# Projections and transposes on two groups of 64 rows, an order of steps per engine, and three biases moved, in an attention and gate kernel

### What does this kernel compute?

```python
xn = layernorm(x)                                  # (4, 512, 256)
q, k, v = split(xn @ Wqkv.T + bqkv)                # 16 heads of 16
q, k = rope(q), rope(k)
att = softmax(where(causal, q @ k.T / sqrt(16), -inf))
s = (att @ v) @ Wo.T + bo
g = silu(einsum('btd,rde->bte', xn, factors) / sqrt(8) + bias)   # rank 8, summed over r
out = x + s * g
```

### What was edited?

- `project_qk`, `project_vg` and (for batches 0 to 2) `project_o` compute two banks together. Each 128-row product becomes two 64-row products. A first pass (`begin_*`) multiplies rows 0 to 63 into the first bank and rows 64 to 127 into the second; a second pass swaps the row groups. The number of matmuls doubles, each with 64 rows and the same columns.
- The transposes of o, of the row maxima, and most of those of x and y, are done as two transposes of 64 rows each into two neighbouring banks. The engines that read them read both banks, with blocks of 64 columns side by side.
- Each engine has its own written order, and each step's bank comes from a table. Every pair has two neighbouring banks, so a reduction of row maxima is always one instruction over both.
- The q and k bias is added by ScalarE on the way out of PSUM for all units but the first; VectorE then multiplies by the cosine in one instruction, GpSimd by the sine.
- The v bias is no longer added to v. It is multiplied with Wo once (`bias_o`) and added to the output bias.
- The factors' first half is loaded ahead of the weights of q and k and summed first; warm-up matmuls drop from 24 to 13 and from 5 to 2.

```diff
-WARM_UP = 24
-KEEP_WARM = 5
+WARM_UP = 13
+KEEP_WARM = 2
+ORDERS = {
+    "tensor": """
+    sum_factors 0 0, turn_x 0 0-1, keep_warm 0 0, begin_qk 0 0, project_qk 0 1, begin_qk 0 2, sum_factors 0 1,
+    project_qk 0 3, begin_vg 0 0, begin_vg 0 2, project_vg 0 1, project_vg 0 3, turn_x 1 0, maxima 0 0,
...
+FIRST_BANKS = (
...
+BY_SCALAR = tuple((b, u) for b in range(B) for u in range(UNITS) if (b, u) != (0, 0))
...
+            load_factors(sp, 0)
             raw = wqk.rearrange("(k p) n -> p k n", p=P)
...
+        def half_products(pe, banks, turn, operands):
+            last = []
+            for n, at in enumerate(operands):
+                last = []
+                for which, (bank, (lhs, rhs, columns)) in enumerate(zip(banks, at)):
+                    rows = side(which + turn)
+                    last.append(pe.matmul(bank[:, columns], lhs[rows], rhs[rows], start=(turn == 0 and n == 0),
+                                          stop=(turn == 1 and n == len(operands) - 1)))
+            return last
...
+        def turn_tiles(pe, banks, tiles, column):
+            for tile, at in zip(tiles, column):
+                for n, bank in enumerate(banks):
+                    mm = pe.transpose(bank[0:math.prod(tile.shape[1:]), at * ROWS:(at + 1) * ROWS], tile[side(n)],
+                                      ident[side(n), side(n)])
+            return mm
...
-                    for n, (k, (a, m)) in enumerate(products):
-                        mm = pe.matmul(ps[:, :], wqk_sb[:, a, k, i * P:(i + 1) * P], xnT[:, m, k, :],
-                                       start=(n == 0), stop=(n == len(products) - 1))
-                    mm.then_inc(done_pe[kind], 1)
+                    first_turn_done(pe, half_products(pe, both_banks(("project_qk", b, i)), 0,
+                                                      qk_operands(b, i, products)), ("project_qk", b, i))
+                elif kind == "project_qk" and i % 2:
+                    pe.wait_ge(s_halves, halved_at[(kind, b, i - 1)])
+                    for mm in half_products(pe, both_banks((kind, b, i - 1)), 1, qk_operands(b, i - 1, products)):
+                        mm.then_inc(done_pe[kind], 1)
...
-                    for t in range(QT):
-                        mm = pe.transpose(ps[:, t * P:(t + 1) * P], oT[:, t * P:(t + 1) * P], ident[:])
-                    mm.then_inc(done_pe[kind], 1)
+                    wait_two_banks(pe, step)
+                    turn_tiles(pe, both_banks(step), [oT[:, t * P:(t + 1) * P] for t in range(QT)], range(QT)
+                               ).then_inc(done_pe[kind], 1)
...
+                elif kind == "by_cos":
+                    dve.wait_ge(*qk_taken(b, 2 * i + 1))
+                    dve.tensor_tensor(rotated[i], biased[i], cos_t[:].unsqueeze(1).broadcast_to([P, 2, T]), ALU.mult
+                                      ).then_inc(s_by_cos, 1)
...
+                    eng.tensor_tensor(by_sin[:], biased[i], sin_t[:].unsqueeze(1).broadcast_to([P, 2, T]), ALU.mult
+                                      ).then_inc(s_by_sin, 1)
...
+                    act.activation(biased[i // 2][:, i % 2, :], ps[:, :], ACT.Identity, bias=bqk_sb[:, i:i + 1], scale=1.0
+                                   ).then_inc(s_biased, 1)
...
-                        last = pool.tensor_tensor(v, v, bias_v.unsqueeze(1).broadcast_to([P, QT, H // 2, HD]), ALU.add)
```

More of the change, by code:

```diff
@@ L1 @@
+import math
 from contextlib import ExitStack
@@ L193 @@
[L193 to L198, removed]
@@ L206, in plan @@
[L206 to L218, removed]
@@ new lines, in in_halves, with turned_by_side, steps_of @@
+def in_halves(kind, b):
+    return kind in BEGUN and (kind != "project_o" or b < B - 1)
+def turned_by_side(kind, b):
+    return kind in TURNED and (kind, b) not in (("turn_x", 0), ("turn_y", B - 1))
+def steps_of(text):
+    order, joined = [], {}
+    for entry in text.split(","):
+        both = entry.split("+")
+        for word in both:
+            kind, b, numbers = word.split()
+            first, _, last = numbers.partition("-")
+            by = 2 if kind == "maxima" or kind == "scores" and len(both) == 2 else 1
+            order += [(kind, int(b), i) for i in range(int(first), int(last or first) + 1, by)]
+        if len(both) == 2:
+            joined[order[-2]] = order[-1]
+    return order, joined
@@ new lines, with banks_for @@
+RING_KINDS = ("turn_x", "bias_o", "sum_factors", "project_qk", "project_vg", "maxima", "first_shift", "shift",
+              "scores", "values", "turn_o", "turn_y", "project_o", "end_values", "end_turn_o", "end_turn_y")
+PAIRED = ("maxima", "scores")
+def banks_for(step):
+    kind, b, i = step
+    if kind in BEGUN.values():
+        (of,) = (name for name in BEGUN if BEGUN[name] == kind)
+        return [(of, b, n) for n in range(i, i + (2 if in_halves(of, b) else 1))]
+    if kind in ON_TWO_BANKS:
+        return [step, step + (1,)]
+    if turned_by_side(kind, b) or kind in PAIRED:
+        return [(kind, b, i), (kind, b, i + 1)]
+    return [step] if kind in RING_KINDS and kind not in BEGUN and step != ("end_values", B - 1, 2) else []
@@ new lines, in block_kernel @@
+def block_kernel(nc, x, wqk, bqk, wv, wo, factors, bias_rows, cos, sin, bv, out):
+    orders = {engine: steps_of(text)[0] for engine, text in ORDERS.items()}
+    joined = steps_of(ORDERS["tensor"])[1]
+    orders["tensor"] = [step for step in orders["tensor"] if step[0] not in PAIRED or step[2] % 2 == 0]
+    pairs_done = set(joined.values())
+    named = {step for order in orders.values() for step in order}
+    named |= {(kind, b, i + 1) for kind, b, i in orders["tensor"] if kind in PAIRED}
+    nth = {}
+    for step in sorted(named):
+        nth[step] = 1 + sum(other[0] == step[0] for other in nth)
+    projected = sorted(step[1:] for step in named if step[0] == "project_qk")
+    bank_of, before_in_bank, held = {}, {}, {}
+    firsts = iter("".join(FIRST_BANKS))
+    for step in orders["tensor"]:
+        for n, entry in enumerate(banks_for(step)):
+            bank = int(next(firsts)) if n == 0 else bank + 1
+            bank_of[entry], before_in_bank[entry], held[bank] = bank, held.get(bank), entry
@@ L370, in ring_bank, with qk_taken, left_by, wait_bank @@
         def ring_bank(step):
-            return ring_ps[ring_place[step] % BANKS]
-        def wait_bank(pe, step):
-            n = ring_place[step] - BANKS
-            if n >= 0:
-                before = ring_order[n]
-                pe.wait_ge(taken[before[0]], nth[before])
-        def wait_two_banks(pe, step):
-            second = step[:2] + (step[2] + 1,)
-            n, m = ring_place[step] - BANKS, ring_place[second] - BANKS
-            if n < 0 or ring_order[n][0] != ring_order[m][0]:
-                wait_bank(pe, step)
-            wait_bank(pe, second)
+            return ring_ps[bank_of[step]]
+        def qk_taken(b, i):
+            by_scalar = (b, i // 2) in BY_SCALAR
+            before = projected[:projected.index((b, i)) + 1]
+            return (s_biased if by_scalar else taken["project_qk"],
+                    sum(((old_b, old_i // 2) in BY_SCALAR) == by_scalar for old_b, old_i in before))
+        def left_by(entry):
+            kind, b, i = entry[:3]
+            if kind == "project_qk":
+                return qk_taken(b, i)
+            return taken[kind], nth[(kind, b, KC - 1 if turned_by_side(kind, b) else i)]
+        def wait_bank(pe, entry):
+            if before_in_bank[entry]:
+                pe.wait_ge(*left_by(before_in_bank[entry]))
+        def wait_two_banks(pe, step):
+            entries = banks_for((BEGUN.get(step[0], step[0]),) + step[1:])
+            found = [left_by(before_in_bank[entry]) for entry in entries if before_in_bank[entry]]
+            if len(found) == 2 and found[0][0] is found[1][0]:
+                found = [(found[0][0], max(found[0][1], found[1][1]))]
+            for semaphore, value in found:
+                pe.wait_ge(semaphore, value)
+        def two_banks(step):
+            return ring[:, bank_of[step]:bank_of[step] + 2, :]
+        def turned(banks, i):
+            return banks.rearrange("p o (n t q) -> p n t o q", n=KC, q=ROWS)[:, i]
+        def halved(banks):
+            return banks[:, :, 0:T // SIDES].rearrange("p o (t q) -> p t o q", q=ROWS)
+        def by_side(columns):
+            return columns.rearrange("p (t o q) -> p t o q", o=SIDES, q=ROWS)
         block = ctx.enter_context(nc.Block())
@@ L445, in _ @@
             sp.dma_start(bias_sb[:], bias_rows).then_inc(s_bias, 16)
-            for kind, b, i in steps:
+            sp.dma_start(bias_v[:], bv).then_inc(s_bias, 16)
+            for kind, b, i in orders["sync"]:
                 if kind == "load":
@@ L568, in _ @@
                 pe.matmul(ring_ps[BANKS - 1][:, :], ident_bf[:], warm, start=True, stop=True)
-            for step in steps:
+            for step in orders["tensor"]:
                 kind, b, i = step
```

(98 more changed lines are left out.)

410 lines of the change are left out of this document (234 added, 176 removed).

### What does the profiler show before the change?

The page is one execution under the profiler, slowest core; times in us unless marked ns, Lnnn a source line. Parts: engine busy times, 40 slices in busy tenths (PEclk is TensorE's granted clock), DMA queues, the critical chain, the costliest instruction groups (busy, mean ns, idle before and its releaser), DMA issues.

```text
span 221.5 us, 5568 instructions
## 1 busy us (share of the span) xinstructions
PE 209.9 (95%) x2193; PEld 141.4 (64%) x2193; DVE 165.8 (75%) x271; ACT 137.1 (62%) x268; POOL 112.8 (51%) x104
## 2 busy tenths in 40 slices
PE   6999998988999999999999999999999999999992
PEld 2478866656657556676875576658757565585571
DVE  7469659969999896976995779769965996832053
ACT  2242280295766584985447996992269568969940
POOL 7783969793480610450679500442770029249902
PEclk9999999999999999999999999999999999999997
DMA  5995815216100440161045400026145000002002
GB/s 174 350 357 187 191 65 198 73 57 202 37 0 9 154 133 1 37 205 53 4 143 186 156 3 6 3 76 205 60 153 182 0 9 3 3 9 95 3 0 95
DMA packets 15789, 21.46 MB, mean 97 GB/s; under 512 B 2068, under 2 KB 9236, under 8 KB 15764
## 3 DMA queue, kind: packets, MB, share of 16 engines
q1 hardware_dynamic: 15248, 20.06, 27.4%
q0 software_dynamic: 192, 0.52, 1.0%
q10 hardware_dynamic: 324, 0.52, 0.7%
HBM read 6.16 MB, written 2.10 MB: 37 GB/s over the span
## 4 chain that ended last, share of the span: by engine, by line
PE 70%; DVE 19%; POOL 3%; issue 3%; ACT 2%; DMA 1%; ACTq 0%; DVEq 0%; POOLq 0%
PE ring_ps L482 15%; DVE rowmax L830 12%; PE ring_ps L548 10%; PE ring_ps L519 9%; PE ring_ps L605 8%; PE ring_ps L624 6%; PE ring_ps L492 5%; PE ring_ps L500 5%; PE ring_ps L568 4%; PE ring_ps L674 3%; PE ring_ps L640 2%; DVE rowmax L837 2%; PE ring_ps L679 1%; DMA stack_k<-parts 1%; DVE by_sin L805 1%
## 5 line engine op out<-in xcount | busy, mean ns | idle before, releaser
L830 DVE TENSOR_REDUCE rowmax<-ring_ps 128x2 f32<-128x768 f32 (+3 forms) x100 | 85.7, 906 | 16.2 <-PE ring_ps L500 15.8
L942 ACT ACTIVATE probs<-ring_ps 128x512 f32<-128x512 f32 x160 | 83.6, 611 | 22.3 <-PE ring_ps L500 11.1
L519 PE MATMUL ring_ps<-stack_k,stack_q 62*128 62x512 f32 (+3 forms) x256 | 37.0, 354 | 2.6 <-DVE rowmax L830 1.5
L482 PE MATMUL ring_ps<-probs,vaug 128*17 128x256 f32 (+3 forms) x528 | 37.8, 426 | 0.0
L548 PE MATMUL ring_ps<-stack_q,stack_k 64*128 64x128 f32 (+3 forms) x256 | 36.3, 353 | 0.8 <-DVE rowmax L830 0.4
L500 PE MATMUL ring_ps<-ident_bf,masks 64*128 64x128 bf16 (+1 forms) x640 | 36.4, 210 | 0.0
L712 POOL TENSOR_TENSOR parts<-parts 128x1024 fp32r<-128x1024 f32 x7 | 16.7, 2382 | 26.8 <-ACT parts L913 26.8
L519 PEld LDWEIGHTS ring_ps<-stack_k,stack_q 62*128 62x128 f32 x256 | 20.9, 186 | 12.1 <-issue 5.5
L482 PEld LDWEIGHTS ring_ps<-probs,vaug 128*17 128x17 f32 x528 | 13.9, 97 | 20.8 <-issue 15.8
L548 PEld LDWEIGHTS ring_ps<-stack_q,stack_k 64*128 64x128 f32 x256 | 20.7, 186 | 8.1 <-issue 5.7
L624 PE MATMUL ring_ps<-wvg_sb,xnT 128*128 128x512 f32 x96 | 25.1, 405 | 0.0
(11 more groups left out here) (95 smaller groups left out, 279.3 us busy)
## 6 DMA issues: line engine op xcount, KB each, us to landing
stack_q<-parts SPq DMA_DIRECT2D x48, 128.0 KB, 2.6
stack_k<-parts SPq DMA_DIRECT2D x42, 128.0 KB, 2.6
probs<-factors SPq DMA_DIRECT2D x2, 1024.0 KB, 9.0
out<-result SPq DMA_DIRECT2D x8, 256.0 KB, 2.1
xbuf<-x SPq DMA_DIRECT2D x3, 512.0 KB, 8.3
xbuf<-x SPq DMA_DIRECT2D x2, 256.0 KB, 2.9
probs<-wqk SPq DMA_DIRECT2D x2, 256.0 KB, 4.4
stack_k<-parts POOLq DMA_DIRECT2D x4, 128.0 KB, 3.6
```

Source lines behind the costliest of these rows:

```text
L482: mm = pe.matmul(ps[32 * s:32 * s + HD + 1, first:end], vaug[:, b % 2, j, h, :], probs[:, slot, col + first - j * P:col + end - j * P], st ...
L519: pe.matmul(ps[:, col:col + (tile + 1) * P], qk[b % 2][0][rows, h // SIDES, tile * P:(tile + 1) * P], qk[b % 2][1][rows, h // SIDES, 0:(ti ...
L830: taking = dve.tensor_reduce(of_both, keys, AX_X, ALU.max)
L942: act.activation(probs[:, chunk % PROB_SLOTS, :], ps[:, :], ACT.Exp, scale=float(HD) ** -0.5).then_inc(taken[kind], 1)
```

### How fast was the old version?

| | |
|---|---|
| time, median of three runs | 222.69 us (222.26 to 223.56) |
| span of the profiled execution (first to last instruction) | 221.5 us |
| TensorE busy | 209.9 us, 95% |
| VectorE busy | 165.8 us, 75% |
| ScalarE busy | 137.1 us, 62% |
| GpSimd busy | 112.8 us, 51% |
| chain that ended last | TensorE 70%, VectorE 19%, GpSimd 3% |
| granted TensorE clock, mean | 0.994 of full speed |

### Faster or slower?

Slower: a run takes 2.3% more time than it did.

The changed kernel takes 227.96 us (median of four runs, 226.73 to 230.93) where the kernel before takes 222.47 us (four runs, 222.15 to 223.56). The ratio is 1.0226, 95% interval 1.0168 to 1.0285: slower by some 2%, where 206 us was forecast. The ratio leaves out the run of 230.93 us, which fell into the chip's slower state.

A forecast was written before the change was run, and what follows sets the result against it. TensorE was taken to set the pace. Transposes 7 us, projections 4.6 and about 6, start 1 and biases 1 to 2 sum to about 20 us; with some lost to fixed orders and longer rotation, 206 us was forecast, 198 to 215.

The forecast's parts named there:

- time taken out of matmuls comes back nearly whole: TensorE, busy for 95% of the span and 70% of the chain of waits, sets the pace, so matmul savings shorten the run.
- Transposes: 148 transposes (shifts, turns of o, most of x and y) on two row groups with half the columns: 7 us saved.
- Projections: Pairs on two row groups replace full-row matmuls: 4.6 us from pace, about 6 us from the vanished change of mode.
- Start: Half the factor sums run before x is ready, but first maxima still wait for the stacked keys' transfer: 1 us saved.
- Biases: Of VectorE's 23.7 us on bias with cosine and sine, 12 us freed, worth 1 to 2 us where TensorE awaits maxima.
- The way to slower that was named: Row groups miss the quick pace, pairs cost 0.33 us; projections lose 16 us, transposes save 7: 232 us (chance slower 0.09).

### Why was the prediction wrong?

**The main cause.** The kernel before is paced by TensorE, and the changed one is not: the time that TensorE saved, it now waits. Behind the first maxima its busy time fell by about 8 us (from 181.4 to 173.3 us), and its idle time rose by 11 (9.0 to 20.2 us). The largest part of the rise is waiting for one of the eight PSUM banks that serve all steps: the waits of scores and row-maximum products for a bank that ScalarE or VectorE had not emptied grew from 2.5 to 9.8 us. The change lets transposes and projections hold two banks at once, ScalarE and VectorE empty them in a new order, and GpSimd rotates longer; how much each of these adds in the changed kernel is not shown. For the first of them the kernel before shows the direction. When projections and the transposes of o and of the row maxima each kept a second bank from other steps, with nothing else altered, it became 10 us slower (233.1 us), though that holds more banks than the change, where two projections share two. The row-group transposes of o and of the row maxima alone saved TensorE 2.8 us of busy time and made that kernel 4.5 us slower (227.8 us).

"Mind PSUM pressure: TensorE tiling speeds up compute but not PSUM evacuation", says the Trainium skill, page "Trainium Kernel Development and Optimization", section "Best Practices". The runs agree: with the exponentials and the row maxima cut to half their columns, which shortens how long these two readers hold a bank, the changed kernel gained 11.5 us and the kernel before 7.1.

**The step that failed: time taken out of matmuls comes back nearly whole.** It was read from TensorE's 95% and from its 70% of the chain of waits that ended last. Both were true of the kernel before: with exponentials and row maxima cut to half their columns, its TensorE idled for 0.9 us in 174. But a high busy share only says that the others keep up with that pace. VectorE was already at 75% and filled 19.75 of the 20 us from 50 to 70 us. With less work TensorE reached the next bank before ScalarE or VectorE had emptied it. No single engine is the new limit: TensorE, ScalarE and VectorE have 33%, 18% and 13% of the chain, and in a run of the changed kernel with ScalarE's exponentials halved, waits for these went and waits for VectorE's row maxima rose from 1.5 to 6.7 us.

**The saving itself was also counted too high.** Transposes and projections were put at 17.6 us. TensorE's busy time behind the first maxima fell by some 11 us where the clock stayed up: to 170.7 us, in a run of the changed kernel with dummy matmuls whose own time is left out here, from 181.4.

**Transposes: right.** Seven us were forecast from half the columns. A turn of o holds TensorE for 0.22 us instead of 0.42, and all transposes together are busy for 17.6 us instead of 25.6.

**Projections: about half.** Of the 10.6 us counted, 4.6 were for a quicker pace of 64-row pairs, and it nearly came: twelve 64-row matmuls take 1.47 us instead of 1.56 for six full ones. The other 6 us were for 64-row scores that would start 0.09 us sooner behind some 65 transposes and projections, once these no longer use all rows. That came behind projections (some 25 places in the trace, about 2 us) but not behind the new transposes, where a pair of 512 columns still took 0.31 to 0.34 us. The reading behind it, that 0.33 us is the price of coming from full-row work, was incomplete: behind the 64-row mask matmuls the first pair takes 0.32 us in the kernel before, too, and 0.31 to 0.34 us in the changed one.

**Start: wrong sign.** A gain of 1 us was counted for summing half of the factors early; the first maxima came 0.3 us later. With 13 warm-up matmuls in place of 24, TensorE idles for 2.5 us before the factors arrive. All five profiled kernels with this start had a stretch at half clock (0.50) before 41 us, and in the kernel before and its two variants that changed only banks or readers there was none. In the changed kernel it lay behind the first maxima. The run with dummy matmuls at two early waits had it ahead of them and took 191.1 us from there on, against 193.5 in the changed kernel and 190.4 in the kernel before; up to 1.4 of the 191.1 us are dummies that ran behind a wait. So the half clock costs 2.4 to 3.8 us, most or all of the 3.4 us of longer span, and otherwise the added waits and what the row groups saved cancel within 1 us. No run kept the clock up throughout, so 223 to 225 us for that is an estimate from these spans.

**Biases: wrong.** Twelve us of VectorE were to come free, with room on ScalarE and GpSimd. It was 8 us, since the cosine products took 1.8 us each on average, up to 3.3 us beside a product on GpSimd, and 1.22 us without one. And room was no measure: the moved bias alone made the kernel before 15 us slower (238.6 us). A product that VectorE took out of its bank now passes through three engines that work in order, and in that run VectorE stood for 12.1 us waiting for ScalarE's copies. In the changed kernel's order that wait is 1.1 us.

**The way to slower that was named did not happen.** It was feared that each pair of 64-row matmuls in a projection would take 0.33 us; they take 0.245 us a pair (1.47 us for six).

**What stays open.** Bias, transposes and projections, each alone in the old order, cost 15, 4.5 and 16 us, far more together than the whole change, and each of the three profiles has a stretch at half clock. So the new order and bank table seem to win back most of it, but no run had them without the rest, and the shares of bias and banks in the changed kernel were not separated: putting the bias back on VectorE within the new order gave 244.4 us, at a mean granted clock of 0.946, which says only that the order doesn't stand that.

### What carries over to other kernels?

Before making the busiest engine faster, ask what it will wait for next: shorten its neighbours in a test kernel, and see whether it has gaps with less work of its own. A product that is split over two row groups here fills two banks at a time, and with the transposes alone the banks cost more (4.5 us slower) than the matmuls gave (2.8 us less busy); count the time that each step holds a bank, from its first matmul to its reader's end. A change of one part is not priced by its own work where every engine runs a fixed order.

### What did the runs show of the hardware?

When VectorE and GpSimd each multiply two tensors from SBUF at the same time, the one that begins second loses about the time that the first still needs. At 48.6 us VectorE began first and took its usual 1.23 us, and GpSimd's product took 3.43 us instead of 2.39. At 152 us GpSimd began first and took 2.39 us, and VectorE's product took 3.32 us instead of 1.22 (start us, us):

```profile
48.58 1.23 DVE L986 TENSOR_TENSOR parts<-parts,cos_t 128x1024 f32<-128x1024 f32 x1 [0.17 <-ACT parts L1099]
...
101.84 1.22 DVE L986 TENSOR_TENSOR parts<-parts,cos_t 128x1024 f32<-128x1024 f32 x1
...
152.17 3.32 DVE L986 TENSOR_TENSOR parts<-parts,cos_t 128x1024 f32<-128x1024 f32 x1
```
```profile
48.63 3.43 POOL L866 TENSOR_TENSOR by_sin<-parts,sin_t 128x1024 f32<-128x1024 f32 x1 [5.77 <-ACT parts L1099]
...
152.01 2.39 POOL L866 TENSOR_TENSOR by_sin<-parts,sin_t 128x1024 f32<-128x1024 f32 x1 [0.25 <-ACT parts L1099]
```

It need not be the same tile: GpSimd's product of gate and normalised x took 3.43 us beside a cosine product at 139.8 us, and 2.38 us at 66.3 us.

The Trainium skill, page "GPSIMD Engine Reference", section "Specifications", says that GpSimd's interfaces to SBUF are shared with VectorE, with contention when a VectorE instruction has two SBUF inputs; these rows agree, and give 1.0 to 2.1 us as the price of one such meeting.

Splitting a contraction that fills all 128 rows into two of 64 was nearly free of loss and nearly free of gain: 1.47 against 1.56 us. And two passes over the same banks back to back lost it again, at 3.3 us against 3.2, where the program lets the second wait for the first to finish.
